# Another beginning for a three-layer interaction network: W0 staged in x, W2's low parts on VectorE, GpSimd issuing layer 0's first rows

## The chip, the core and the metric

The kernel runs on one NeuronCore of a Trainium2 chip. The metric is the device time of one execution, in microseconds (us). Five engines work side by side, each through its own instructions in order: PE (TensorE, the matmuls), DVE (VectorE), ACT (ScalarE), POOL (GpSimd) and SP (SyncE, which here only issues transfers). They wait for one another by semaphores. A transfer (DMA) is issued by SP, ACT or POOL, takes a stretch of that engine's time to issue, and lands later.

## The reference

512 samples, each with 40 embedding rows of 32 numbers, gathered from 40 tables. Three layers of 200 maps follow; per sample, with `e` the 40x32 embeddings:

```python
e = jnp.stack([tbl_0[ids[:, 0]], ..., tbl_39[ids[:, 39]]], axis=1)      # 512, 40, 32
h = e; outs = []
for i, (W, bias) in enumerate(params):                                    # three layers
    x = jnp.einsum('bhd,bmd->bhmd', h, inputs).reshape(B, -1, D)          # products of all pairs
    y = relu(jnp.einsum('oi,bid->bod', W, x) + bias[None, :, None])       # 200 maps
    if i != 2: h, direct = jnp.split(y, 2, axis=1)                        # 100 go on, 100 are output
    else:      direct = y
    outs.append(direct)
z = jnp.concatenate(outs, axis=1).sum(-1)                                 # 512, 400
h = relu(concatenate([z, dense_ctx], 1) @ W_top1 + b_top1)                # 416 -> 512
h = relu(h @ W_top2 + b_top2);  y = h @ W_top3                            # 512 -> 256 -> 1
```

## The kernel before

**Units, steps, layers.** The samples are cut into 64 units of 8 (256 columns each), two units to a block of 16 samples. A unit goes through layer 0 in 2 steps (4 and 3 tiles of 120 pair products) and through layers 1 and 2 in 8 steps each (4 tiles of 125 pair products). The list `HEAD` writes out the first steps; from the third round on a loop body repeats. In order, `HEAD` holds steps 0 and 1 (layer 0 of unit 0), 2 and 3 (layer 0 of unit 1), 4 to 11 (layer 1 of unit 0), 12 and 13 (layer 0 of unit 2), 14 to 21 (layer 1 of unit 1), 22 to 29 (layer 2 of unit 0), and so on: each later round is layer 0 of a unit, layer 1 of the one before it, layer 2 of the one before that.

**A step.** DVE multiplies (`multiply`, L397 for layer 0, L404 for the others: `x` from `hr`, the layer's input maps spread over partitions, and `e_rep`, the embeddings repeated; layer 0 reads `e_near_far`, 8 rows of embeddings). ACT rounds the product to the matmul's reduced precision (`high_part`, L475, into `xh`). DVE takes what was lost (`low_part`, L411, into `xl`), two steps behind its multiply. PE multiplies `xh` by the weights' high and low parts (L611) and `xl` by the high part (L618), and sums in PSUM. At a layer's last step ACT copies half of the sums (`take_half`, L492), DVE adds the halves (`add_halves`, L418), PE turns them over (`turn_over`, L630), ACT makes the next layer's `h` (`hidden`, L499), and SP spreads it into `hr` in 8 transfers (`load_h`, L309).

**Weights.** Each layer's weights are held as a high and a low part. W0 is the sum of two loads. W1 and W2 come in 8 chunks each, into borrowed rooms (`w_rooms`: room 0 is in `hr2`, 1 in `z`, 2 in `yraw`, 3 in `hr1`, 4 and 5 in `e_rep1`). ACT makes a chunk's high part, and its low part is a subtraction: on DVE for W1 (L432), on POOL for W2 (L268). A room is free for the next chunk when the low part is made. `e_rep1` can take embeddings (`load_e`, L302, 16 transfers) only when the chunks in rooms 4 and 5 are done.

**Embeddings.** POOL gathers a block's rows (L246, 5 indirect transfers) and writes them to a scratch tensor in HBM (L216); for block 0 SP and ACT write them. SP then loads them from there: `load_e0` is 8 rows into `e_near_far` (L294, L296), `load_e` the repeated form. Units 0 and 1 are block 0; unit 2 needs block 1.

**Order.** Nothing schedules at run time: each engine follows its program, and what stands behind a waiting instruction waits too. SP's beginning is written by hand: unit 0's rows, `e_rep0`, unit 1's rows, the last W1 chunks, `load_h(0, 0)` (layer 1, unit 0), unit 2's rows, W2 chunks as rooms come free, between them `load_e(1, 0, 1, j)` into `e_rep1`, then `load_h(0, 1)` (layer 1, unit 1).

## Time and profile before

| | |
|---|---|
| median of 3 runs | 2880.75 us (2880.22, 2880.75 and 2888.18) |
| profiled execution | 2887.84 us, of which the span of its trace is 2886.2 us |
| PE busy | 2794.4 us, 97% of the span |
| DVE busy | 2720.4 us, 94% |
| ACT busy | 1892.0 us, 66% |
| POOL busy | 535.6 us, 19% |

The span is the time from the first to the last record. A matmul's end is modelled, so a busy PE need not be a PE at its peak. [...] Only the first 5% and the last 3% of the span show anything but a full PE.

### The profile page before, as it was taken

Reading aid. Unit: us, or ns where it says so; the run is one execution under the profiler, and the core shown is the slowest. Engines: PE = TensorE matmul, PEld = TensorE weight load, DVE = VectorE, ACT = ScalarE, POOL = GpSimd, SP = SyncE. Lnnn points to the kernel's source line nnn. Section 1 sums busy time; section 2 is a strip of 40 time slices with the busy share of each in tenths; the row PEclk is TensorE's granted clock in tenths of the full one; section 3 lists DMA queues with packets and bytes.
Section 4 is the critical chain, followed back from the end, with each engine's and each line's share of the span. In section 5 each row is a group of like instructions: output and inputs, shape, how many; then the busy total and the mean of one; then the engine's idle time right before and its main releaser. Section 6 shows DMA issues by size and latency. Waiting matters only on the chain.

```text
span 2886.2 us, 63934 instructions
## 1 busy us (share of the span) xinstructions
PE 2794.4 (97%) x19048; PEld 2779.6 (96%) x19048; DVE 2720.4 (94%) x2508; ACT 1892.0 (66%) x5570; POOL 535.6 (19%) x454
## 2 busy tenths in 40 slices
PE   1699999999999999999999999999999999999998
PEld 1699999999999999999999999999999999999996
DVE  3699999999999999999999999999999999999993
ACT  2566666766766666666666676666666666676662
POOL 2697666666620000000000000000000000000000
PEclk7799999999999999999999999999999999999998
DMA  4333333333333223233233233222322322322310
GB/s 125 101 87 78 80 82 80 80 81 81 80 75 74 69 71 74 69 71 75 67 71 77 65 70 76 67 70 74 70 69 72 71 70 71 73 70 71 80 41 4
DMA packets 234433, 211.64 MB, mean 73 GB/s; under 512 B 35252, under 2 KB 231860, under 8 KB 234149
## 3 DMA queue, kind: packets, MB, share of 16 engines
q1 hardware_dynamic: 220257, 201.94, 28.6%
q0 software_dynamic: 13056, 6.46, 1.3%
q10 hardware_dynamic: 944, 1.68, 0.2%
q14 instruction: 161, 1.32, 0.1%
q8 instruction: 15, 0.25, 0.0%
HBM read 140.47 MB, written 3.93 MB: 50 GB/s over the span
## 4 chain that ended last, share of the span: by engine, by line
PE 93%; DVE 2%; SPq 2%; issue 1%; DMA 1%; POOL 1%; ACT 0%; DVEq 0%; POOLq 0%; ACTq 0%
PE ps L611 56%; PE ps L618 33%; PE ps L630 3%; DVE xl L411 1%; DVE x L404 1%; SPq L302 1%; PE ps L660 1%; POOL w L268 1%; SPq L296 1%; SPq L309 1%; PE ps L668 0%; DMA rows<-in_table,idx 0%; DMA hr<-hr 0%; DMA e_rep<-in_w 0%; DVE yraw L418 0%
## 5 line engine op out<-in xcount | busy, mean ns | idle before, releaser
L611 PE MATMUL ps<-w,xh 125*128 125x400 f32 (+1 forms) x9088 | 1882.8, 349 | 74.3 <-ACT xh L475 49.9
L475 ACT ACTIVATE xh<-x 125x1024 fp32r<-125x1024 f32 (+2 forms) x1152 | 1207.6, 1048 | 723.9 <-PE ps L618 598.5
L611 PEld LDWEIGHTS ps<-w,xh 125*128 125x128 f32 (+1 forms) x9088 | 1587.4, 190 | 75.8 <-issue 50.3
L411 DVE TENSOR_TENSOR xl<-x,xh 125x1024 fp32r<-125x1024 f32 (+2 forms) x1152 | 1392.4, 1209 | 79.0 <-PE ps L618 39.0
L404 DVE TENSOR_TENSOR x<-hr,e_rep 125x1024 f32<-125x1024 f32 x1024 | 1249.5, 1220 | 35.5 <-DMA hr<-hr 35.5
L618 PEld LDWEIGHTS ps<-w,xl 125*128 125x128 f32 (+1 forms) x9088 | 1191.9, 192 | 14.7 <-DVE xl L411 14.7
L618 PE MATMUL ps<-w,xl 125*128 125x200 f32 (+1 forms) x9088 | 1187.1, 273 | 14.1 <-DVE xl L411 14.1
L512 ACT ACTIVATE ps<-ps,bias_sb 100x32 f32<-100x32 f32 x2032 | 504.9, 249 | 0.0
L512 ACT ACTIVATION_READ_ACCUMULATOR ps<-ps,bias_sb (+1 forms) x2032 | 402.2, 198 | 0.0
L246 POOL DMA_INDIRECT rows<-in_table,idx x160 | 287.9, 1800 | 70.0 <-issue 45.9
L492 ACT ACTIVATE yraw<-ps 128x400 f32<-128x400 f32 x192 | 97.0, 505 | 175.7 <-PE ps L618 175.7
L216 POOL DMA_DIRECT2D scratch_e<-rows x248 | 137.0, 553 | 83.5 <-DMA rows<-in_table,idx 65.9
L397 DVE TENSOR_TENSOR x<-e_near_far 120x1024 f32<-120x1024 f32 (+1 forms) x128 | 138.8, 1086 | 3.3 <-DMA e_near_far<-scratch_e 3.3
L630 PE MATMUL ps<-ident,yraw 128*100 128x128 f32 x768 | 115.7, 272 | 1.5 <-DVE yraw L418 1.5
L418 DVE TENSOR_TENSOR yraw<-ps,yraw 128x400 f32<-128x400 f32 x192 | 109.2, 569 | 6.3 <-ACT yraw L492 6.3
L239 POOL TENSOR_TENSOR idx<-ids_sb,base_sb 128x5 int32<-128x5 int32 x32 | 84.7, 2646 | 68.3 <-DMA scratch_e<-rows 64.0
L630 PEld LDWEIGHTS ps<-ident,yraw 128*100 128x100 f32 x768 | 80.5, 128 | 1.9 <-DVE yraw L418 1.9
L499 ACT ACTIVATE hr<-ps,bias_sb 100x256 f32<-100x256 f32 x128 | 59.6, 466 | 7.6 <-PE ps L630 7.6
L268 POOL TENSOR_TENSOR w<-hr,w 128x800 fp32r<-128x800 f32 x3 | 15.5, 5178 | 58.2 <-ACT w L485 58.2
L485 ACT ACTIVATE w<-hr 128x800 fp32r<-128x800 f32 x3 | 2.6, 871 | 24.6 <-DMA hr<-in_w 24.6
L660 PE MATMUL ps<-z,e_near_far 104*128 104x496 f32 (+1 forms) x64 | 17.9, 434 | 0.0
L660 PEld LDWEIGHTS ps<-z,e_near_far 104*128 104x128 f32 x64 | 10.4, 208 | 6.8 <-issue 6.8
(37 smaller groups left out, 64.9 us busy)
## 6 DMA issues: line engine op xcount, KB each, us to landing
e_near_far<-scratch_e SPq DMA_DIRECT2D x512, 120.0 KB
e_rep<-scratch_e SPq DMA_DIRECT2D x512, 120.0 KB
hr<-hr SPq DMA_DIRECT2D x512, 80.0 KB
hr<-hr SPq DMA_DIRECT2D x512, 45.0 KB
e_rep<-scratch_e SPq DMA_DIRECT2D x512, 5.0 KB
scratch_e<-rows POOLq DMA_DIRECT2D x217, 16.0 KB, 2.2
rows<-in_table,idx POOLq DMA_INDIRECT x160, 5.7
e_rep<-in_w SPq DMA_DIRECT2D x4, 400.0 KB, 5.0
```

What stands on the lines that cost most here:

```text
L216: eng.dma_start(scratch[bass.ds(b * ROWS_E + f0, n), :].rearrange("f (s d) -> (f s) d", d=DIM), rows[0:n * BLOCK_B, c, :]).then_inc(writte ...
L246: pool.indirect_dma_start(rows[:, c, :], None, table, bass.IndirectOffsetOnAxis(ap=idx[:, c:c + 1], axis=0)).then_inc(landed, 16)
L397: nc.vector.tensor_tensor(o, near, e_near_far[0:K0, 1 + s.t0:1 + s.t0 + s.tiles, :], ALU.mult).then_inc(x_ready, 1)
L404: nc.vector.tensor_tensor(o, hr[l][0:K1, 0:HG, :], e_rep[s.parity][0:K1, s.q:s.q + 1, :].broadcast_to([K1, HG, UC]), ALU.mult).then_inc(x_ ...
L411: nc.vector.tensor_tensor(xl[0:s.k, s.at % LBUF, 0:s.tiles, :], x[0:s.k, s.at % XBUF, 0:s.tiles, :], xh[0:s.k, s.at % HBUF, 0:s.tiles, :]. ...
L418: nc.vector.tensor_tensor(yraw[:, s.layer, :, :], ps[:, b:b + GROUPS, 0:MAPS], yraw[:, s.layer, :, :], ALU.add)\
L475: nc.scalar.activation(xh[0:s.k, s.at % HBUF, 0:s.tiles, :], x[0:s.k, s.at % XBUF, 0:s.tiles, :], ACT.Copy).then_inc(xh_ready, 1)
L492: nc.scalar.activation(yraw[:, s.layer, :, :], ps[:, b:b + GROUPS, MAPS:2 * MAPS], ACT.Copy).then_inc(y_half[s.layer], 1)
L512: ins = nc.scalar.activation(y, y, ACT.Relu, bias=bias_sb[:, 2 * l + part:2 * l + part + 1], accum_out=z[0:HALF, l if l < 2 else 2 + part, ...
L611: nc.tensor.matmul(ps[:, acc_bank(s.layer, c), 0:2 * MAPS], xh[0:s.k, buf_h, a, c * P:(c + 1) * P], w[s.layer][0:s.k, t, :, :].rearrange(" ...
L618: mm = nc.tensor.matmul(ps[:, acc_bank(s.layer, c), 0:MAPS], xl[0:s.k, buf_l, a, c * P:(c + 1) * P], w[s.layer][0:s.k, t, 0, :], start=Fal ...
L630: mm = nc.tensor.transpose(ps[0:HALF, yt_bank(s.event_at), at:at + P], yraw[:, s.layer, c, part * HALF:(part + 1) * HALF], ident[:, :])
```

## The change

All of it lies ahead of the loop. (1) W0's two halves are staged in `x` instead of `e_rep`, one loaded by SP and one by ACT, both first. (2) ACT loads six W1 chunks at once (four before). (3) Layer 0's rows for units 0 and 1 are split: for unit 0 SP issues rows 0 to 4 and POOL rows 5 to 7, for unit 1 POOL issues all eight; DVE waits for the rows of a step and not for all. (4) PE turns unit 0's layer 0 sums over right behind step 1, where it did so behind step 3. (5) W2's low parts are made by DVE, in other rooms (`ROOMS2`), and the loads and the high parts are put in other places. (6) POOL writes block 1 to scratch behind unit 1's rows.

```diff
-ROOMS2 = [0, 1, 4, 5, 0, 1, 0, 1]
+ROOMS2 = [4, 5, 2, 0, 1, 2, 4, 5]
@@ POOL @@
             gather(0, first=True)
...
+            pool.wait_ge(scratch0_written, 16 * WRITES)
+            for r in range(5, TILES0 + 1):
+                load_e0_row(pool, 0, 0, r, e0_first[0])
             gather(1)
-
-            for c in range(CHUNKS):
-                pool.wait_ge(w2_high, c + 1)
-                nc.gpsimd.tensor_tensor(w[2][:, c * CHUNK:(c + 1) * CHUNK, 1, :], w_rooms[ROOMS2[c]],
-                                        w[2][:, c * CHUNK:(c + 1) * CHUNK, 0, :].bitcast(F32),
-                                        ALU.subtract).then_inc(w2_low, 1)
+            pool.wait_ge(x_ready, N0)
+            for r in range(TILES0 + 1):
+                load_e0_row(pool, 0, 1, r, e0_first[1 if r < 5 else 2])
+            write_block(1)
@@ SP @@
-            load_e0(0, 0, 0)
-            sp.wait_ge(w0_low, 1)
+            sp.wait_ge(scratch0_written, 16 * WRITES)
+            for r in range(5):
+                load_e0_row(sp, 0, 0, r, e0_loaded[0])
+            for c in range(6, CHUNKS):
+                sp.wait_ge(w1_low, c - 5)
+                load_w(sp, w1, c, ROOMS1[c])
             for j in range(MG):
                 load_e(0, 0, 0, j)
-            sp.wait_ge(x_ready, N0)
-            load_e0(1, 0, 1)
-            for c in range(4, CHUNKS):
-                if ROOMS1[c] in ROOMS1[:c]:
-                    sp.wait_ge(w1_low, ROOMS1.index(ROOMS1[c]) + 1)
-                load_w(sp, w1, c, ROOMS1[c])
+            for c in range(3):
+                sp.wait_ge(w1_low, ROOMS1.index(ROOMS2[c]) + 1)
+                load_w(sp, w2, c, ROOMS2[c])
             sp.wait_ge(w1_low, 4)
             load_h(0, 0)
+            for c in range(3, 5):
+                sp.wait_ge(w1_low, CHUNKS)
+                load_w(sp, w2, c, ROOMS2[c])
             sp.wait_ge(x_ready, 2 * N0)
             load_e0(2, 1, 0)
-            for c in range(4):
-                sp.wait_ge(w1_low, max(n for n in range(CHUNKS) if ROOMS1[n] == ROOMS2[c]) + 1)
+            for c in range(5, CHUNKS):
+                sp.wait_ge(w2_low, ROOMS2.index(ROOMS2[c]) + 1)
                 load_w(sp, w2, c, ROOMS2[c])
-            sp.wait_ge(w2_low, 4)
-            for c in range(4, 6):
-                load_w(sp, w2, c, ROOMS2[c])
+            sp.wait_ge(w2_low, CHUNKS)
             for j in range(MG):
                 load_e(1, 0, 1, j)
-            for c in range(6, CHUNKS):
-                sp.wait_ge(w2_low, c - 1)
-                load_w(sp, w2, c, ROOMS2[c])
             sp.wait_ge(x_ready, BEFORE)
             load_h(0, 1)
@@ PE @@
-                if p >= 2 and HEAD[p - 2].last:
+                if p == N0 - 1:
+                    turn_over(s)
+                elif p > N0 + 1 and HEAD[p - 2].last:
                     turn_over(HEAD[p - 2])
```

**The places.** On SP the stretch from unit 0's `h` to unit 1's embeddings. The names are the destination and the source of a transfer; `in_w` is a chunk of weights. Before, unit 2's rows stand behind unit 0's `hr` and W2's first six chunks behind those:

```order
L309 DMA hr<-hr 45x1x256
L294 DMA e_near_far<-scratch_e 120x1x256 [waits scratch_written,bias_loaded,x_ready]
L296 DMA e_near_far<-scratch_e 120x1x256 x7
L225 DMA hr<-in_w 128x800 [waits w1_low]
L225 DMA z<-in_w 128x800 [waits w1_low]
L225 DMA e_rep<-in_w 128x800 [waits w1_low] x2
L225 DMA hr<-in_w 128x800 [waits w2_low]
L225 DMA z<-in_w 128x800
L302 DMA e_rep<-scratch_e 120x1x256 [waits scratch0_written]
```

The same stretch of SP in the changed kernel:

```order
L230 DMA e_rep<-in_w 128x800 [waits w1_low] x2
L230 DMA yraw<-in_w 128x800 [waits w1_low]
L318 DMA hr<-hr 80x1x256 [waits h_made1,bias_loaded,w1_low]
...
L230 DMA hr<-in_w 128x800 [waits w1_low]
L230 DMA z<-in_w 128x800 [waits w1_low]
L226 DMA e_near_far<-scratch_e 120x1x256 [waits scratch_written,bias_loaded,x_ready]
L226 DMA e_near_far<-scratch_e 120x1x256 x7
L230 DMA yraw<-in_w 128x800 [waits w2_low]
L230 DMA e_rep<-in_w 128x800 [waits w2_low] x2
L311 DMA e_rep<-scratch_e 120x1x256 [waits scratch0_written,w2_low]
```

Three chunks of W2 now stand ahead of `hr`, two behind it, and the last three behind unit 2's rows, which wait for block 1 in scratch (`scratch_written`).

On DVE the stretch around the first steps of layer 1, before:

```order
L418 TENSOR_TENSOR yraw<-ps,yraw 128x400 [waits y_half0]
L432 TENSOR_TENSOR w1<-hr2,w1 128x4x200 [waits w1_high]
L432 TENSOR_TENSOR w1<-z,w1 128x4x200 [waits w1_high]
L404 TENSOR_TENSOR x<-hr1,e_rep0 125x1024 [waits h_loaded1,e_loaded0_0,xl_ready]
L404 TENSOR_TENSOR x<-hr1,e_rep0 125x1024 [waits e_loaded0_1,xl_ready]
L404 TENSOR_TENSOR x<-hr1,e_rep0 125x1024 [waits e_loaded0_2,xl_ready]
L411 TENSOR_TENSOR xl<-x,xh 125x1024 [waits x_used,xh_ready]
```

and in the changed kernel:

```order
L445 TENSOR_TENSOR w2<-hr2,w2 128x4x200 [waits w2_high]
L445 TENSOR_TENSOR w2<-z,w2 128x4x200 [waits w2_high]
L412 TENSOR_TENSOR x<-hr1,e_rep0 125x1024 [waits h_loaded1,e_loaded0_0,xl_ready]
L412 TENSOR_TENSOR x<-hr1,e_rep0 125x1024 [waits e_loaded0_1,xl_ready]
L445 TENSOR_TENSOR w2<-yraw,w2 128x4x200 [waits w2_high]
L412 TENSOR_TENSOR x<-hr1,e_rep0 125x1024 [waits e_loaded0_2,xl_ready]
L419 TENSOR_TENSOR xl<-x,xh 125x1024 [waits x_used,xh_ready]
```

W2's chunk 5 (`yraw`) now stands between the multiplies of steps 5 and 6; chunks 6 and 7 follow one step apart.

On POOL, in the changed kernel, what stands between the first gather and the write of block 1 (before, the write followed the second gather at once):

```order
L226 DMA e_near_far<-scratch_e 120x1x256 [waits scratch0_written]
L226 DMA e_near_far<-scratch_e 120x1x256 x2
L250 TENSOR_TENSOR idx<-ids_sb,base_sb 128x5
L257 DMA rows<-in_table,idx 128x32 [waits idx_ready,ids_loaded]
L257 DMA rows<-in_table,idx 128x32 x4
L226 DMA e_near_far<-scratch_e 120x1x256 [waits x_ready]
L226 DMA e_near_far<-scratch_e 120x1x256 x7
L216 DMA scratch_e<-rows 128x32 [waits gathered]
```

Eleven rows of `e_near_far` have moved from SP into POOL's queue, ahead of the write that unit 2's rows on SP wait for.

## Rows read from the trace of the kernel before

**Rows 1.** Busy time of each engine by stretch (us; x instructions)

```profile
0.00:144.00 144.00, 63.42 (x355) 62.28 (x356) 67.74 (x63) 51.45 (x111) 61.53 (x49) 0.79 0.39 113
118.00:140.00 22.00, 20.26 (x127) 20.20 (x128) 22.00 (x22) 15.42 (x44) 14.99 (x14) 0.86 0.27 58
1010.00:1443.00 433.00, 433.00 (x2987) 433.00 (x2986) 426.84 (x394) 295.32 (x876) 0.00 (x0) 1.00 0.30 71
```

**Rows 2.** Waits up to 250 us: total us, times, longest us

```profile
DVE x L404 <- DMA hr<-hr: 28.3, 2, 14.5
SPq L225 <- POOL w L268: 20.3, 1, 20.3
```

**Rows 3.** Timeline of SP's queue: start us, us, transfer, count

```profile
16.94 0.81 SPq L294 DMA_DIRECT2D e_near_far<-scratch_e  x1
17.79 5.63 SPq L296 DMA_DIRECT2D e_near_far<-scratch_e  x7
23.54 10.79 SPq L302 DMA_DIRECT2D e_rep<-scratch_e  x16
61.38 6.14 SPq L309 DMA_DIRECT2D hr<-hr  x8
74.18 0.49 SPq L225 DMA_DIRECT2D hr<-in_w  x1
97.20 11.12 SPq L302 DMA_DIRECT2D e_rep<-scratch_e  x16
109.32 23.77 SPq L309 DMA_DIRECT2D hr<-hr  x16
```

**Rows 4.** Timeline of DVE: start us, us, instruction [idle before <-releaser]

```profile
22.05 0.99 DVE L432 TENSOR_TENSOR w<-hr,w 128x800 fp32r<-128x800 f32 x1
26.30 2.09 DVE L397 TENSOR_TENSOR x<-e_near_far 120x1024 f32<-120x1024 f32 x2 [3.27 <-DMA e_near_far<-scratch_e]
69.46 3.50 DVE L404 TENSOR_TENSOR x<-hr,e_rep 125x1024 f32<-125x1024 f32 x3 [14.48 <-DMA hr<-hr]
74.01 1.22 DVE L404 TENSOR_TENSOR x<-hr,e_rep 125x1024 f32<-125x1024 f32 x1
76.28 1.22 DVE L404 TENSOR_TENSOR x<-hr,e_rep 125x1024 f32<-125x1024 f32 x1
83.57 1.22 DVE L404 TENSOR_TENSOR x<-hr,e_rep 125x1024 f32<-125x1024 f32 x1
117.33 1.22 DVE L404 TENSOR_TENSOR x<-hr,e_rep 125x1024 f32<-125x1024 f32 x1 [13.81 <-DMA hr<-hr]
```

**Rows 5.** Timeline of POOL, in the same form

```profile
18.49 1.82 POOL L246 DMA_INDIRECT rows<-in_table,idx  x1 [0.78 <-POOL idx L239]
25.40 0.94 POOL L246 DMA_INDIRECT rows<-in_table,idx  x1 [0.30 <-issue]
28.35 4.39 POOL L216 DMA_DIRECT2D scratch_e<-rows  x8 [2.00 <-DMA rows<-in_table,idx]
79.07 11.78 POOL L268 TENSOR_TENSOR w<-hr,w 128x800 fp32r<-128x800 f32 x1 [46.32 <-ACT w L485]
92.65 3.68 POOL L268 TENSOR_TENSOR w<-e_rep,w 128x800 fp32r<-128x800 f32 x2
130.67 2.93 POOL L216 DMA_DIRECT2D scratch_e<-rows  x5 [0.45 <-issue]
136.56 11.13 POOL L239 TENSOR_TENSOR idx<-ids_sb,base_sb 128x5 int32<-128x5 int32 x1 [2.95 <-DMA scratch_e<-rows]
148.50 18.15 POOL L246 DMA_INDIRECT rows<-in_table,idx  x1 [0.81 <-POOL idx L239]
```

**Rows 6.** Timeline of PE and ACT around layer 0's first sums

```profile
33.71 0.81 PE L618 MATMUL ps<-w,xl 120*128 120x200 f32 x6
60.82 0.47 ACT L499 ACTIVATE hr<-ps,bias_sb 100x256 f32<-100x256 f32 x1 [7.61 <-PE ps L630]
```

**Rows 7.** Timeline of ACT: a high part of a W2 chunk

```profile
78.04 0.87 ACT L485 ACTIVATE w<-hr 128x800 fp32r<-128x800 f32 x1 [3.60 <-DMA hr<-in_w]
```

More of the change, by code:

```diff
@@ L188, in build_tower @@
         bias_loaded = sem("bias_loaded")
-        e0_loaded = sem("e0_loaded")
+        e0_first = [sem(f"e0_first{n}") for n in range(3)]
+        e0_loaded = [sem(f"e0_loaded{q}") for q in range(N0)]
         e_loaded = [[sem(f"e_loaded{r}_{j}") for j in range(MG)] for r in range(2)]
@@ L293, in load_e0 @@
                 written(unit, half)
-                sp.dma_start(e_near_far[0:K0, 0, :], unit_rows(half, parity, 0, [[COLS, FIELDS], [0, DIST]])).then_inc(e0_loaded, 16)
-                for t in range(TILES0):
-                    sp.dma_start(e_near_far[0:K0, 1 + t, :],
-                                 unit_rows(half, parity, DIST * t, [[COLS, FIELDS], [COLS, DIST]])).then_inc(e0_loaded, 16)
+                for r in range(TILES0 + 1):
+                    load_e0_row(sp, half, parity, r, e0_loaded[0 if r <= STEPS0[0][1] else 1])
             def load_e(unit, half, parity, j):
@@ L313, in _ @@
             sp.dma_start(base_sb[:, :], base).then_inc(ids_loaded, 16)
[L314 to L318 removed]
+            load_w0(sp, w0a, w0a_st)
             sp.dma_start(bias_sb[:, :], bias).then_inc(bias_loaded, 16)
@@ L537, in run @@
                     between(line, p)
-            for c in range(4):
+            load_w0(act, w0b, w0b_st)
+            for c in range(6):
                 load_w(act, w1, c, ROOMS1[c])
+            act.wait_ge(w0_summed, 1)
+            nc.scalar.activation(w[0][0:K0, :, 0, :], w0a_st[0:K0], ACT.Copy).then_inc(w0_high, 1)
             for c in range(GATHERS):
@@ L544, in _ @@
                     write_rows(act, 0, c, FIELDS + GF * c, ROWS_E, scratch0_written)
[L545 to L546 removed]
             act.wait_ge(bias_loaded, 16)
[L548 removed]
+            for c in range(6):
                 w1_high_part(c)
[L550 to L557 removed]
+            for s in HEAD[0:N0]:
+                high_part(s)
+            for c in range(6, CHUNKS):
+                w1_high_part(c)
+            take_half(HEAD[N0 - 1])
+            hidden(HEAD[N0 - 1])
+            for c in range(3):
+                w2_high_part(c)
+            for s in HEAD[N0:2 * N0]:
+                high_part(s)
+            for c in range(3, 5):
+                w2_high_part(c)
             for p in range(2 * N0, len(HEAD)):
```

90 lines of the change are left out of this document (48 added, 42 removed).

## The prediction, on record before the changed kernel was run

> **What bounds the kernel now.** I read the busy time by stretch first [rows 1]. In the middle PE works 433.00 of 433.00 us at clock 1.00: nothing in the change touches that part, and no saving of another engine is worth anything there. In the first 144 us PE works 63.42 us, some of it at half clock, so about 80 us of waiting lie ahead of the loop, and only there can this change act. The question is then when the head ends. The waits [rows 2] name DVE waiting for `hr` (28.3 us in two waits) and SP waiting for POOL's low parts of W2 (20.3 us). The timelines show the order. DVE multiplies step 4 (layer 1, unit 0) at 69.46, after `hr` was issued from 61.38 to 67.52 [rows 3, 4], and step 14 (layer 1, unit 1) at 117.33, after 13.81 us idle [rows 4]. From step 14 on DVE and PE run without a gap, so **the start of step 14 is the end of the head**: the rest of the span, 2886.2 - 117.33 = 2768.9 us, is taken as fixed. In front of it stand, backwards, eight `hr` transfers (109.32 to 117.33 with their landing, 8.01), sixteen `e_rep` transfers (97.20, 11.12) and the first four low parts of W2 on POOL, of which the first took 11.78 us and the next two 3.68 together [rows 3, 5].
>
> **The start of the changed kernel.** Block 0 is in scratch at 16.94, when SP issues its first row [rows 3]. I leave this term where it is: the gathers on POOL are the same, and W0's preparation has left the way. ACT's three scratch writes now stand behind six chunks in ACT's queue instead of four; I allow 1 us for that in the range and nothing in the sum. Unit 0's rows: five on SP at 0.81 each end at 21.0, and with the landing of before (26.30 - 23.42 = 2.88) step 0 begins at 23.9 instead of 26.30 [rows 3, 4]. PE ended unit 0 at 34.52, 8.2 us after that multiply [rows 4, 6], so now at 32.1. Then come four short instructions (half copied, halves added, turned over, `h` made; the last took 0.47 [rows 6]); I estimate 2.4 us for all, so `h` is there at 34.5 instead of 61.29. SP meanwhile issues two W1 chunks (1.0), `e_rep0` (10.79) and three W2 chunks (1.5), which ends at 34.3, then `hr` (8.08 from issue to multiply, 61.38 to 69.46): layer 1 of unit 0 could start at 42.6 [rows 3, 4]. It does not: chunks 3 and 4 of W2, issued behind `hr` at 40.6 and 41.1, stand ahead of step 4 on DVE. With 3.86 us from issue to ACT (74.18 to 78.04), 0.87 on ACT and 0.99 on DVE for each, step 4 begins at about 47.4 [rows 3, 4, 7].
>
> **The path that I take to set the end** runs through POOL, because unit 2's rows on SP wait for block 1, W2's chunk 5 stands behind them on SP, and DVE's step 6 stands behind chunk 5.
>
> 1. POOL's rows. No row shows POOL issuing one. From below: its plain transfers took 4.39 / 8 = 0.55. From above: a quiet gather is 0.94 + 0.30 = 1.24 [rows 5]. SP pays 0.81 for such a row and 0.49 for a simple chunk [rows 3], so these are the dearer kind; I take 0.90. Three rows: 16.94 to 19.6.
> 2. POOL's `idx` addition. Such additions took 11.78 and 11.13 us where DVE was packed and 1.84 where it was idle [rows 5]. DVE makes six W1 low parts back to back (0.91 apart, from about 15.9) until 21.4, so the addition ends there, and the first gather starts at 22.4. Five gathers took 18.49 to 26.34 = 7.85 before, beside the same kind of DVE work, and take 5.9 if quiet; 6.9 gives 29.3.
> 3. Unit 1's eight rows at 0.90: 36.5. Eight writes of block 1, 4.39: 40.9. Landing between 2.00 and 2.95 [rows 5], 2.4: **43.3**.
> 4. Unit 2's eight rows on SP, 16.94 to 23.42 = 6.48: 49.8. (SP itself is ready at 41.6.)
> 5. Chunk 5: 3.86 to ACT, 0.87 there: DVE begins it at 54.6.
> 6. DVE then runs chunk 5, step 6's multiply and step 4's low part, chunk 6, the next such pair, chunk 7. A pair is 76.28 - 74.01 = 2.27 [rows 4], a chunk 0.91, the last 0.99: 7.35, so 62.0.
> 7. `e_rep1` is free only then: 11.12, to 73.1. The other condition of `hr` for unit 1, that step 11 is multiplied, comes at 62.0 + (83.57 - 76.28) + 1.22 = 70.5 [rows 4], inside it. `hr`: 8.01. Step 14 at **81.1**.
>
> 117.33 - 81.1 = **36.2 us less**. The span becomes 2850.0, and with the 1.6 us around it the profiled time 2851.6.
>
> Cost set to nothing: the eight subtractions that DVE takes over from POOL (8 us). Three lie in DVE's wait for `hr`, two in its wait for their own chunks, three are term 6; with no such cover they would be 8 us. The parting of a step's row waits and PE's early turn over cost no instruction.
>
> **Which time it is measured against.** The profiled execution took 2887.84, the three others 2880.22, 2880.75 and 2888.18: two groups about 7.4 us apart. In the middle all is packed, so the gap has to be in the head or the tail. POOL's first subtraction waited 11.78 - 1.84 = 9.9 us for a pause of DVE; where four of them slip in ahead (4 x 1.84 = 7.4) the head is that much shorter. I hold it likelier that the gap is of this kind. Then it goes with the subtractions, and the new median is near the new profile: **2851.6**, 29 us under the old median. If the gap lies elsewhere, the median falls by the whole 36.2, to 2844.5.
>
> [...] With DVE busy 22.00 of 22 us, five plain POOL transfers took 2.93, 0.59 each; at 148.50, in the packed part, a gather took 18.15 [rows 1, 5]. So the plain transfer is hardly held and the gather is. [...]
>
> **The rivals.**
> - *The gap between runs lies elsewhere*: 2841 to 2847, middle 2844.5, as above. Chance 0.22.
> - *POOL is held in its queue* by DVE. If five gathers and eight rows each cost what a slowed gather did, 1.82 + 0.31 = 2.13 [rows 5], they take 27.7 instead of 14.1: 13.6 later, 2865 (2857 to 2872). For: everything on the path stands behind POOL. Against: DVE is idle for most of 26 to 36. Chance 0.17. [...]
> - *POOL is starved, and the kernel gets slower.* The place is the second gather: three of its five transfers at 18.15 instead of 0.94 add 51.6, giving 2903. It decides from 37.8 us of delay, where the time passes 2889.4. Against: such lengths stand only in stretches where DVE never rests. Chance 0.03.
> - *The change is made and brings nothing*: the time is waited for in another place ahead of step 14, 2872 to 2889. It would take a wait of 25 us that I can't find, since `hr1`, the sums and `e_near_far` are all free early. Chance 0.04.
> - *Shorter yet*, under 2841: POOL's rows at 0.55 bring only 1.7, as SP's 41.6 then decides, so both the gap and an error of mine would be needed. Chance 0.03.
>
> **How the numbers follow.** The likeliest, 0.51: 2851.6, with its own range 2848 to 2857. Its low end is SP as the bound (-1.7) and no wait for the addition; its high end has rows at 1.24 (+2.7), gathers at 7.85 (+1.0), a chunk late by 1 in step 5 and 1 at the start. The range that leaves out 2 in 10 takes in the first rival and the near edge of the second: 2841 to 2859. About 0.3% (8.6 us) is what a measurement of this kernel can tell from no change; faster than 2872 holds 0.93, within it 0.04, slower 0.03.
>
> **What would show it.** In the new trace: step 0 at about 24, unit 1's rows on POOL ending near 36.5, unit 2's rows on SP starting near 43 and not at 41.6, chunk 5's high part near 54, `e_rep1` issued from 62, step 14 at 81. PE without a gap from there on, and POOL's rows near 0.9 each. If unit 2's rows start at 41.6, POOL was not the bound; if step 14 waits for something other than `hr`, the path is wrong. The forecast fails if POOL's plain transfers of this shape are several us long, or if a transfer's landing beside the others is far over 3.9. Three runs of the new kernel within 1 us of its profile would speak for the gap having gone.

## The result, and the profile after

| | before | after |
|---|---|---|
| median | 2887.46 us (6 runs, 2880.22 to 2888.85) | 2858.20 us (6 runs, 2855.77 to 2859.54) |
| profiled execution, its span | 2887.84, 2886.2 | 2859.03, 2857.4 |
| start of step 14 on DVE | 117.33 | 85.35 |
| rest of the span | 2768.9 | 2772.05 |

The ratio on record is 0.9904, 95% interval 0.9891 to 0.9918 (the quotient of the two medians printed here is 0.9899). The forecast was 2851.6 in a range of 2841 to 2859. The sign was right, and so was the chain from unit 2's rows to step 14; what those rows wait for was not, and the size was 7.4 us off in the profile. Of these, 4.25 lie ahead of step 14 (81.1 forecast, 85.35 found) and 3.15 behind it.

In the first 144 us PE now works 93.8 us where it worked 63.4, with a granted clock (the third number from the end, as a share of full speed; "half clock" is 0.50) of 0.91 for 0.79, and the middle is as full as before [rows 1]:

```profile
0.00:144.00 144.00, 93.84 (x564) 92.03 (x565) 106.19 (x101) 72.16 (x165) 98.24 (x80) 0.91 0.50 137
978.60:1411.60 433.00, 433.00 (x2989) 433.00 (x2988) 426.84 (x394) 295.05 (x876) 0.00 (x0) 1.00 0.29 71
```

SP's queue in the changed kernel, to be read against [rows 3]:

```profile
12.83 3.60 SPq L216 DMA_DIRECT2D scratch_e<-rows  x5
20.11 4.07 SPq L226 DMA_DIRECT2D e_near_far<-scratch_e  x5
38.74 6.13 SPq L318 DMA_DIRECT2D hr<-hr  x8
45.44 0.42 SPq L230 DMA_DIRECT2D z<-in_w  x1
45.98 6.54 SPq L226 DMA_DIRECT2D e_near_far<-scratch_e  x8
52.56 0.50 SPq L230 DMA_DIRECT2D yraw<-in_w  x1
66.04 10.79 SPq L311 DMA_DIRECT2D e_rep<-scratch_e  x16
77.38 6.01 SPq L318 DMA_DIRECT2D hr<-hr  x8
```

DVE, against [rows 4]: step 0, step 4, chunk 5 and step 14.

```profile
27.30 2.09 DVE L405 TENSOR_TENSOR x<-e_near_far 120x1024 f32<-120x1024 f32 x2 [2.86 <-DMA e_near_far<-scratch_e]
51.19 2.35 DVE L412 TENSOR_TENSOR x<-hr,e_rep 125x1024 f32<-125x1024 f32 x2
58.68 0.99 DVE L445 TENSOR_TENSOR w<-yraw,w 128x800 fp32r<-128x800 f32 x1 [5.13 <-ACT w L507]
85.35 1.23 DVE L412 TENSOR_TENSOR x<-hr,e_rep 125x1024 f32<-125x1024 f32 x1 [5.49 <-DMA hr<-hr]
```

POOL, against [rows 5], and `h` of unit 0 on ACT, against [rows 6]:

```profile
20.39 2.06 POOL L226 DMA_DIRECT2D e_near_far<-scratch_e  x3 [8.63 <-DMA scratch_e<-rows]
30.59 5.27 POOL L226 DMA_DIRECT2D e_near_far<-scratch_e  x8
35.23 4.95 POOL L216 DMA_DIRECT2D scratch_e<-rows  x8
45.11 0.19 POOL L250 TENSOR_TENSOR idx<-ids_sb,base_sb 128x5 int32<-128x5 int32 x1 [4.92 <-DMA scratch_e<-rows]
38.17 0.47 ACT L521 ACTIVATE hr<-ps,bias_sb 100x256 f32<-100x256 f32 x1 [1.35 <-PE ps L657]
```

The chain is the forecast one, in the forecast order, from unit 2's rows (45.98) over chunk 5, chunk 7, `e_rep1` and `hr` to step 14. What feeds unit 2's rows is different: block 1 was in scratch at 45.1, and SP, which had waited for `h` until 38.7, had become free only at 45.86. So SP was the later of the two, by 0.8 us. The profiles of e9 and e13 below, whose programs are the same up to step 12, show it too: SP free at 48.0 and 47.0, block 1 there at 45.4 and 46.4.

Behind step 14 the half clock takes something back. PE at steps 12 to 15 (columns as in [rows 6]):

```profile
87.76 1.14 PE L645 MATMUL ps<-w,xl 120*128 120x200 f32 x8 [2.76 <-DVE xl L419]
88.74 1.92 PE L638 MATMUL ps<-w,xh 120*128 120x400 f32 x6
93.26 2.92 PE L638 MATMUL ps<-w,xh 125*128 125x400 f32 x8
96.90 1.65 PE L638 MATMUL ps<-w,xh 125*128 125x400 f32 x8
```

The granted clock is 0.50 from 90 to 95 us, behind the wait of 2.76. Step 14's eight matmuls take 2.92 instead of 1.63 to 1.71, and step 15 starts 11.55 us after step 14's multiply on DVE; it took 10.00 before (127.33 against 117.33). That is 1.55 us. From there the two traces run 30.4 us apart through the whole middle. The other 1.5 us are lost at the end, in the stretch from the last step ahead of the top layers' wait to their last matmuls: 30.54 us (2785.19 to 2815.73) against 29.03 before (2815.60 to 2844.63), again with the clock at half behind a wait (0.50 from 2790 to 2795 us, 0.71 on average from 2790 to 2800):

```profile
2789.22 2.03 PE L645 MATMUL ps<-w,xl 125*128 125x200 f32 x8 [2.40 <-DVE xl L419]
2791.05 2.92 PE L638 MATMUL ps<-w,xh 125*128 125x400 f32 x8
2793.77 1.86 PE L645 MATMUL ps<-w,xl 125*128 125x200 f32 x8
2795.43 13.72 PE L689 MATMUL ps<-z,e_near_far 104*128 104x496 f32 x32
```

These two places hold all of the difference. From step 14's multiply to PE's step 15 it takes 9.99 or 10.00 us in the profiles of before, e4, e5, e7, e10, e15 and e16, 10.78 to 10.93 in e3, e6 and e12, 11.40 to 11.57 here and in e1, e8, e9 and e13, and 12.71 in e2. From the last step ahead of the tail's wait (2785.19 here) to the top layers' first matmul (2795.43) it takes 7.34 to 7.40 in e3, e6, e7, e12 and e13, 8.93 to 8.98 in before, e1, e2, e4, e5, e8, e10, e15 and e16, 9.76 in e9 (its wait is 3.21 us, the others' 2.4) and 10.24 here. Without both, the rest of the span is 2749.8 to 2750.3 in all sixteen profiles.

### The profile page after: what moved, and what is told of

Same layout as the page of the kernel before. It is cut to its first block, busy times and chain, and to the rows that moved or that the text cites. A ratio compares the mean times of both kernels' runs of the same rounds, so it can differ in the third digit from the quotient of the medians.

```text
span 2857.4 us, 64055 instructions
## 1 busy us (share of the span) xinstructions
PE 2796.0 (98%) x19048; PEld 2780.5 (97%) x19048; DVE 2728.0 (95%) x2516; ACT 1896.1 (66%) x5570; POOL 493.6 (17%) x457
## 3 DMA queue, kind: packets, MB, share of 16 engines
q10 hardware_dynamic: 1362, 3.17, 0.4%
## 4 chain that ended last, share of the span: by engine, by line
PE 94%; DVE 2%; SPq 1%; DMA 1%; issue 1%; ACT 0%; DVEq 0%; ACTq 0%
PE ps L638 56%; PE ps L645 34%; PE ps L657 3%; DVE xl L419 1%; DVE x L412 1%; PE ps L689 1%; SPq L318 1%; DMA x<-in_w0a 0%; SPq L311 0%; PE ps L697 0%; SPq L226 0%; DMA hr<-hr 0%; DMA yraw<-in_w 0%; DVE yraw L426 0%; DMA e_near_far<-scratch_e 0%
## 5 line engine op out<-in xcount | busy, mean ns | idle before, releaser
L257 POOL DMA_INDIRECT rows<-in_table,idx x160 | 268.0, 1675 | 67.7 <-issue 42.5
L250 POOL TENSOR_TENSOR idx<-ids_sb,base_sb 128x5 int32<-128x5 int32 x32 | 81.1, 2534 | 72.0 <-DMA scratch_e<-rows 68.7
```

Source lines behind the costliest of these rows:

```text
L257: pool.indirect_dma_start(rows[:, c, :], None, table, bass.IndirectOffsetOnAxis(ap=idx[:, c:c + 1], axis=0)).then_inc(landed, 16)
```

## The experiments

All against runs of the kernel before on the same chip; the ratios and intervals are those on record. "Step 14" is its start on DVE in the profile. Each kernel has one profile, and chance moves it: e9 and e13 have the changed kernel's program up to there, and their step 14 is at 87.13 and 86.21 against 85.35. Differences of 2 us between single profiles say little, nor do differences of 2 us between medians whose ranges overlap.

| kernel | median us (range) | ratio, interval | step 14 | span less step 14 |
|---|---|---|---|---|
| e2 low parts on DVE alone | 2884.32 (2882.07 to 2886.44) | 0.9997, 0.9987 to 1.0008 | 112.51 | 2771.7 |
| e3 early turn alone | 2874.57 (2873.55 to 2877.16) | 0.9965, 0.995 to 0.9979 | 103.68 | 2768.2 |
| e5 all rows on SP | 2863.07 (2862.32 to 2864.27) | 0.9918, 0.99 to 0.9936 | 92.68 | 2768.9 |
| e6 late turn | 2873.40 (2872.27 to 2874.08) | 0.9955, 0.9937 to 0.9972 | 102.60 | 2768.0 |
| e12 before again | 2882.21 (2880.05 to 2888.85) | 1.0002, 0.9992 to 1.0012 | 111.32 | 2768.2 |
| e4 chunks held | 2857.75 (2856.40 to 2859.30) | 0.9919, 0.9902 to 0.9935 | 85.94 | 2768.9 |
| e8 writes first | 2857.78 (2854.47 to 2859.94) | 0.9913, 0.9897 to 0.993 | 87.84 | 2770.5 |
| e10 four chunks early | 2856.09 (2855.96 to 2856.84) | 0.9907, 0.989 to 0.9923 | 85.48 | 2768.9 |
| e15 chunks after the writes | 2856.63 (2855.76 to 2858.36) | 0.991, 0.9894 to 0.9927 | 87.92 | 2768.8 |
| e9 filler at step 12 | 2859.18 (2857.94 to 2860.18) | 0.9915, 0.9899 to 0.9932 | 87.13 | 2771.3 |
| e13 filler at the end | 2856.50 (2855.73 to 2859.80) | 0.9911, 0.9898 to 0.9925 | 86.21 | 2769.0 |
| e1 chunks ahead of rows | 2853.52 (2853.35 to 2854.38) | 0.9903, 0.9887 to 0.992 | 81.26 | 2770.4 |
| e7 other rooms | 2849.58 (2848.07 to 2850.32) | 0.9889, 0.9873 to 0.9906 | 78.71 | 2767.7 |
| e16 rooms, chunks after | 2849.23 (2848.24 to 2851.80) | 0.9889, 0.9872 to 0.9905 | 77.39 | 2769.2 |

### Which part of the change brings the gain

**e2**, the kernel before with only W2's low parts moved:

```diff
@@ POOL @@
-            for c in range(CHUNKS):
-                pool.wait_ge(w2_high, c + 1)
...
-                                        ALU.subtract).then_inc(w2_low, 1)
@@ DVE, in the loop over p @@
+                if 0 <= p - 2 * N0 - 3 < CHUNKS:
+                    w2_low_part(p - 2 * N0 - 3)
```

> The kernel before with one part of the change: W2's eight low parts on DVE, one behind each of eight steps, everything else as it was. Theory one (POOL's first subtraction waits for DVE's pause, and that wait is what splits the runs of before into 2880.5 and 2888): the 17.3 us from 79.07 to 96.36 shrink to about 8, step 14 starts 8 to 10 us earlier, the time is 2877 to 2880, and the runs lie within 2 to 3 us of one another. Theory two (the whole gain of the change is the subtraction leaving POOL): 2858. Theory three (the gap between runs comes from elsewhere, as from PE's clock): the median falls, but the runs still form two groups some 7 us apart.

None of the three theories has this number: the time is that of before, in one band of 4.4 us that spans the gap between the two groups. Step 14 came 4.8 us earlier than in the first profile, but no earlier than in the second one (e12, 111.32). That POOL's leaving brings the gain by itself is refuted.

**e3**, the kernel before with only the early turn over (on ACT and DVE the half, its sum and `h` move up with it), and `load_h(0, 0)` moved ahead of unit 1's rows on SP. On PE:

```diff
-                if p >= 2 and HEAD[p - 2].last:
+                if p == N0 - 1:
+                    turn_over(s)
+                elif p > N0 + 1 and HEAD[p - 2].last:
```

> The kernel before with another part alone: unit 0's sums of layer 0 are turned over right behind step 1, and SP issues layer 1's hr for unit 0 before unit 1's rows. If the head's path decides, step 4 starts near 63 instead of 69.5 (unit 1's rows now wait 6 us behind hr), step 14 starts some 6 us earlier, and the time falls by about 6. If POOL's subtractions alone decide, nothing changes (within 2 us).

It brings 7 us by the medians on its chip (2881.82 to 2874.57), as expected.

**e6**, the changed kernel with the turn over behind step 3 again (and ACT's `hidden` behind unit 1's high parts), and **e5**, the changed kernel with all eleven rows back on SP (of the edit, unit 1's eight are shown):

```diff
@@ e6, PE @@
-                if p == N0 - 1:
-                    turn_over(s)
-                elif p > N0 + 1 and HEAD[p - 2].last:
+                if p >= 2 and HEAD[p - 2].last:
@@ e5, SP, behind e_rep0 @@
+            sp.wait_ge(x_ready, N0)
+            for r in range(TILES0 + 1):
+                load_e0_row(sp, 0, 1, r, e0_first[1 if r < 5 else 2])
```

> The changed kernel with unit 0's sums turned over behind step 3 again. h comes some 15 us later (behind PE's step 3 at 53 instead of 38), hr behind it, and W2's chunks 3 to 7 stand behind hr on SP: step 14 near 99 and the time 13 to 15 us above the changed kernel, 2872. If unit 0's h is not on the path: within 2 us of 2858.

> The changed kernel with layer 0's rows of units 0 and 1 all issued by SP, unit 1's between e_rep0 and W2's first chunks. If SP's queue is what the head waits for (unit 2's rows started at 45.98, when SP came free at 45.9, with block 1 in scratch at 45.1), three rows more ahead of step 0 cost 2.4 and eight more ahead of hr cost 5 to 6.5: step 14 near 93, the time 7 to 9 us above the changed kernel, 2866. If POOL's queue was the bound, taking eleven rows off it gives time back: at or under 2858.

Without the early turn the changed kernel loses 15 us, without the rows on POOL 5 (2873.40 and 2863.07 against 2858.20); step 14 was expected near 99 and 93 and is at 102.60 and 92.68. Alone the turn is worth 7: the parts lean on one another, since each shortens one queue ahead of unit 2's rows and the later queue decides.

### The two groups of runs before

**e12** is the kernel before, unchanged, profiled once more.

> The kernel before, profiled a second time, unchanged. Its runs fall into two groups 7 us apart, near 2881 and near 2888, and its first profile was of the upper one. If this profile falls in the lower group: the theory of the prediction (GpSimd's first subtraction, 11.78 us in the first profile, gets in within one pause of VectorE) shows it at 4 us or less and step 14 at about 110 instead of 117.33; the rival has step 14 at 117 here too, and the 7 us somewhere between it and the end of the program. If it falls in the upper group again, it shows step 14 at 117 and says nothing of the gap.

It fell in the lower group (2881.15). POOL's subtractions in this profile:

```profile
79.93 1.91 POOL L268 TENSOR_TENSOR w<-hr,w 128x800 fp32r<-128x800 f32 x1 [47.45 <-ACT w L485]
81.81 2.90 POOL L268 TENSOR_TENSOR w<-z,w 128x800 fp32r<-128x800 f32 x1
84.66 5.69 POOL L268 TENSOR_TENSOR w<-e_rep,w 128x800 fp32r<-128x800 f32 x2
```

The first took 1.91 us where it had taken 11.78 [rows 5]. DVE, in the same stretch:

```profile
80.77 2.15 DVE L411 TENSOR_TENSOR xl<-x,xh 125x1024 fp32r<-125x1024 f32 x1 [1.03 <-ACT xh L475]
82.84 2.94 DVE L404 TENSOR_TENSOR x<-hr,e_rep 125x1024 f32<-125x1024 f32 x1
85.70 2.89 DVE L411 TENSOR_TENSOR xl<-x,xh 125x1024 fp32r<-125x1024 f32 x1
88.52 2.91 DVE L404 TENSOR_TENSOR x<-hr,e_rep 125x1024 f32<-125x1024 f32 x1
```

Here DVE happened to wait 1.03 us for ACT from 79.74 to 80.77, and POOL's subtraction began inside that wait, at 79.93. From then on the two ran beside one another and both were slower: DVE's three instructions from 82.84 on took 2.9 us each instead of 1.22, and POOL's second to fourth subtractions 2.90 and twice 2.85 instead of 1.87 and twice 1.84. In the first profile DVE had no such wait; POOL's subtraction, begun at 79.07, ended at 90.85, 1.8 us into the pause that DVE entered at 89.07. So it is a race for one short wait. The first four ended at 90.35 instead of 96.33, SP sent `e_rep1` at 91.22 instead of 97.20, and step 14 came at 111.32 instead of 117.33. The spans are 6.7 us apart (2879.5 and 2886.2). Of 67 runs of the kernel before, 20 lie from 2885.8 to 2890.3, 47 from 2878.8 to 2882.9 and none between; the ten runs of e2, whose POOL makes no subtraction, lie evenly from 2882.1 to 2886.4. So the gap was this race, as the prediction held likelier, and the changed kernel no longer has it (its six runs lie within 3.8 us). It also means that of the 29.3 us between the medians in the table above, some 6 are the luck of which group the old median fell in: against the lower group (2881) the change is worth 23. The prediction had "29 us under the old median", and its old median, 2880.75, was one of the lower group. The 29.3 of the table is not that number come true.

### Why the start is late

**e8** puts ACT's writes to scratch ahead of W0's high part again. **e4** lets ACT issue W1's chunks only when W0 has landed. **e10** loads four chunks at first and two behind the writes. **e15** issues those two only when the writes have landed. e8 has of e15 only the moved high part; e10 has all but the wait for the writes, with the high part behind the two chunks:

```diff
@@ e4, ACT @@
             load_w0(act, w0b, w0b_st)
+            act.wait_ge(w0_loaded, 32)
             for c in range(6):
@@ e15, ACT @@
-            for c in range(6):
+            for c in range(4):
                 load_w(act, w1, c, ROOMS1[c])
-            act.wait_ge(w0_summed, 1)
-            nc.scalar.activation(w[0][0:K0, :, 0, :], w0a_st[0:K0], ACT.Copy).then_inc(w0_high, 1)
             for c in range(GATHERS):
...
+            act.wait_ge(w0_summed, 1)
+            nc.scalar.activation(w[0][0:K0, :, 0, :], w0a_st[0:K0], ACT.Copy).then_inc(w0_high, 1)
+            act.wait_ge(scratch0_written, 16 * WRITES)
+            for c in range(4, 6):
+                load_w(act, w1, c, ROOMS1[c])
```

> The changed kernel with ScalarE's three writes to scratch put ahead of its high part of W0 again, as in the kernel before; all loads stay. This parts the two ways in which the early loads can delay the start: by ScalarE's queue (the writes stand behind W0, which lands late) or by the DMA engines (everything in flight is slow). If the queue alone: the writes go out at 12.9 with SP's, land near 17, and SP's first row is at 17 to 17.5 instead of 20.11; time about 2855. If the full DMA engines delay the writes too: SP's own five writes, issued from 12.83, land at about 19 as well, the first row stays within 1 us of 20.1, and the time stays within 1.5 us of 2858.

> The changed kernel with one wait more: ScalarE issues W1's first six chunks only when W0 has landed. Theory one (the chunks' 2.4 MB, issued right behind W0, share the DMA engines with it, and W0's late landing at 14.3 us is what holds ScalarE's three writes to scratch until 16.0 and so the first row of unit 0 until 20.11): W0 lands at 8 to 9 us, ScalarE's high part of it is done before the gathers have landed, the writes go out near 13, and SP's first row is at 17 to 18 as before the change (16.94); step 14 follows 2 to 3 us earlier than 85.35, and the time is about 2855.5. Theory two (W0 is slow by itself, 120 partitions in pieces of 5.6 KB read with a stride, and the chunks do it no harm): W0 lands at 12 or later, the first row stays at 20 or goes later, since the chunks too now land later (VectorE's six low parts end past 23 and push step 0), and the time stays at 2858 or rises by up to 3.

> The changed kernel with only four of W1's chunks loaded at the beginning, as in the kernel before; the other two are issued behind ScalarE's writes to scratch, and W0's high part follows them. Theory one (the start is late since 3.8 MB instead of 2.95 MB are in flight while the gathers and the writes go, and the gathers take 6.9 instead of 5.7 us and the writes 3.2 instead of 1.5): with 2.95 MB again SP's first row is at 17 to 18 instead of 20.11, and step 14 about 2.5 us before 85.35; time about 2855.5. Theory two (it is W0 in strided pieces ahead of everything, not the number of bytes): the first row stays at 19.5 or later, and the time stays within 1.5 us of 2858.

> The changed kernel with four chunks of W1 at the beginning as before, ScalarE's writes to scratch ahead of W0's high part, and the other two chunks issued only when all of block 0's writes have landed. In the runs so far the first row of unit 0 stays at 19.4 to 20.3 us whenever 3.8 MB have been issued by 15 us, whichever queue they are on and in whichever order. Theory one (the full DMA engines delay the gathers and the writes' landing: 3.7 us from SP's last write to its first row instead of 1.1 before): here the same 2.95 MB are ahead of the writes as in the kernel before, the engines have little in flight from 15 us on, and the first row is at 17 to 17.5; step 14 comes 2 to 3 us earlier and the time is 2855 to 2856. Theory two (the writes land late for another reason, W0's strided pieces or its split over two queues): the first row stays at 19 or later and the time at 2856 to 2858.

The first row went out at 20.32, 19.41, 19.66 and 18.29 (20.11, 20.42 and 20.20 in the changed kernel, e9 and e13). ACT's queue by itself was not the cause: ACT's writes, which the changed kernel issues at 16.00, went out at 13.56 in e8, and the first row came no earlier. The stretches of the trace (as in [rows 1]; the last two columns are the DMA engines' share and GB/s) show the engines full. The changed kernel:

```profile
5.00:15.00 10.00, 0.00 (x0) 0.00 (x0) 0.66 (x1) 1.28 (x1) 5.46 (x7) 1.00 1.01 276
15.00:18.00 3.00, 0.00 (x0) 0.00 (x0) 1.56 (x2) 1.78 (x2) 0.00 (x0) 1.00 0.72 255
```

The kernel before, first with W1's chunks in flight and then while block 0's writes land:

```profile
3.00:6.00 3.00, 0.00 (x0) 0.00 (x0) 0.00 (x0) 0.00 (x0) 0.19 (x1) 1.00 1.05 398
15.00:18.00 3.00, 0.00 (x0) 0.00 (x0) 1.01 (x2) 2.88 (x3) 0.66 (x3) 1.00 0.13 19
```

And e15:

```profile
15.00:18.00 3.00, 0.00 (x0) 0.00 (x0) 1.57 (x2) 2.08 (x2) 0.00 (x0) 1.00 0.28 56
```

W0 (two loads of 656 KB) and six chunks of 400 KB keep the engines at a share of 1.01 until 15 us and 0.72 until 18, where four chunks had left them at 0.13. SP's row waits 3.7 us for the writes, 2.8 in e15 and 1.8 in e16 (first row 17.69), 1.1 before. As an estimate, two chunks more are 0.82 MB, at 276 GB/s 3.0 us, against the 3.17 that were missing. The runs show less: e15 came between its theories (17 to 17.5, or 19 and later). It differs from e8 in the two late chunks alone, and its first row is 2.0 us earlier. The gathers still take 6.7 us to land in e10 and e15 (medians; 5.7 before), and 4.2 in e4, whose chunks go out only from 9.71; there SP's writes, beside the chunks, take 4.0. And the bytes only change places. In e15 the two late chunks share the engines with unit 0's rows, POOL's three rows land in 5.5 us instead of 3.5, step 0 is at 29.31 instead of 27.30, and step 14 comes no earlier (87.92). So the bytes in flight are shown to make up more than half of the delay (1.8 in e15 and 2.4 in e16, of 3.2 us); the rest was not parted. With the changed kernel's rooms no order that was tried made the head shorter by it.

### Where 3 us behind step 14 went

**e9** and **e13** are the changed kernel with matmuls whose results nobody uses, 14 ahead of step 12's wait for `xl`, or 12 ahead of the wait near the end (there into bank 0 of `ps`):

```diff
+                for n in range(fill):
+                    nc.tensor.matmul(ps[:, 4, 0:2 * MAPS], w[0][0:K0, 0, 0, 0:P],
+                                     w[0][0:K0, n % TILES0, :, :].rearrange("p h n -> p (h n)"),
+                                     start=True, stop=True, skip_group_check=True)
                 pe.wait_ge(xl_ready, s.n + 1)
```

> The changed kernel with fourteen matmuls more, which compute nothing that is used (W0's own first columns by W0's rows of 400, into a bank of layer 2 that is cleared later), ahead of step 12's wait for its low part, where TensorE stands idle for 2.76 us and from where its granted clock falls to 0.50 for 5 us. At full clock each takes 0.20 us, so they fill about 2.8 us. Theory one (3 us of the missing gain are the half clock after this wait, 1.56 of them at steps 12 to 15 and the rest by the phase that it leaves to the end of the program): the clock stays at 1.00 from 85 to 95 us, step 14's eight matmuls take 1.7 instead of 2.92 us, step 15 begins 1.5 us earlier than 96.90, and the time falls by 1.5 to 3 us, to 2855 to 2856.5. Theory two (the clock falls there whatever TensorE does, or it falls later instead): the half clock is met elsewhere, and the time stays within 1 us of 2858 or rises by up to 1.

> The changed kernel with twelve matmuls more near the end, which compute nothing that is used, ahead of the wait for the low part two steps before the top layers, where TensorE stands idle for 2.40 us (2786.8 to 2789.2) and then runs at half clock for 5 us in one profile and for none in another. Theory one (the time between step 14 and the end is longer than before by what the half clock takes in this place; whether it is met is chance, and it is this that spreads the runs from 2855.8 to 2859.5): the eight second matmuls take 1.04 us here instead of 2.03, the next eight 1.63 instead of 2.92, the profile is 2 to 3 us shorter from there on, and the median falls to 2855.5 to 2856.5 with a narrower spread. Theory two (the half clock is only put off to the tower's matmuls, as the first filler put it off by 5 us): the tower's 32 matmuls take 14.5 us or more instead of 13.7, and the time stays within 1 us of 2858.

In the changed kernel the trace has the wait of 2.76 us (87.76) and the clock at 0.50 from 90 to 95 us, and eight matmuls of 125x400 take 1.65 us at full clock (96.90), 0.21 each. In e9 the fourteen fillers take 2.70 us, 0.19 each. The clock is 1.00 from 85 to 95 us (0.91 and 0.50 in its two halves without the filler) and falls later, behind the next wait (0.50 from 96 to 98):

```profile
86.63 2.70 PE L642 MATMUL ps<-w 120*128 120x400 f32 x14
94.31 0.64 PE L661 MATMUL ps<-ident,yraw 128*100 128x128 f32 x4 [1.84 <-DVE yraw L426]
94.71 2.37 PE L638 MATMUL ps<-w,xh 125*128 125x400 f32 x8
96.88 1.86 PE L649 MATMUL ps<-w,xl 125*128 125x200 f32 x8
```

Step 15 (98.53) is 11.40 us behind step 14's multiply, against 11.55: nothing gained. That the filler kept the clock up is not shown, though. e13 has no filler here and waits the same 2.76 us, and its profile looks the same, with the clock at 1.00 from 84 to 94 us and the half clock behind the next wait (0.50 from 95 to 96):

```profile
88.63 1.14 PE L652 MATMUL ps<-w,xl 120*128 120x200 f32 x8 [2.76 <-DVE xl L419]
93.39 0.65 PE L664 MATMUL ps<-ident,yraw 128*100 128x128 f32 x4 [1.84 <-DVE yraw L426]
93.79 2.75 PE L644 MATMUL ps<-w,xh 125*128 125x400 f32 x8
```

In e10 the half clock comes earlier, right behind the wait (0.50 from 88 to 90 us, 1.99 us for the first eight matmuls), it is over by step 14's (1.00 from 92 us on, 1.71), and step 15 is only 10.00 us behind the multiply. So what costs time is where the half clock falls, and that differs from profile to profile.

In e13 the half clock is gone where the filler stands (1.00 from 2785 to 2800 us):

```profile
2787.53 2.34 PE L632 MATMUL ps<-w 120*128 120x400 f32 x12
2790.11 1.14 PE L652 MATMUL ps<-w,xl 125*128 125x200 f32 x8 [0.24 <-DVE xl L419]
2791.09 1.65 PE L644 MATMUL ps<-w,xh 125*128 125x400 f32 x8
2793.45 13.49 PE L696 MATMUL ps<-z,e_near_far 104*128 104x496 f32 x32
```

The stretch to the top layers' last matmuls takes 27.47 us instead of 30.54 (2786.06 to 2813.53). But the median fell by 1.7 only and the ranges overlap, and the spread did not narrow as theory one had it. So this place costs up to 3.1 us in an execution; how often was not settled. In the profiles of e3, e6, e7 and e12 it costs nothing without a filler (in e7 1.14, 1.65 and 13.49 for the same three groups), so one profile does not show that the filler did it.

### Taking out the chain that was left

**e1** loads W2's chunks 5 to 7 ahead of unit 2's rows (two loops on SP change places). **e7** gives chunks 6 and 7 the rooms of chunks 3 and 4, so that `e_rep1` is free after chunks 0 and 1, and loads half of it ahead of chunks 6 and 7 and half behind unit 2's rows:

```diff
@@ e7 @@
-ROOMS2 = [4, 5, 2, 0, 1, 2, 4, 5]
+ROOMS2 = [4, 5, 2, 0, 1, 2, 0, 1]
@@ SP @@
+            sp.wait_ge(w2_low, 3)
+            load_w(sp, w2, 5, ROOMS2[5])
+            for j in range(4):
+                load_e(1, 0, 1, j)
+            for c in range(6, CHUNKS):
+                sp.wait_ge(w2_low, c - 2)
+                load_w(sp, w2, c, ROOMS2[c])
             sp.wait_ge(x_ready, 2 * N0)
             load_e0(2, 1, 0)
...
-            for j in range(MG):
+            for j in range(4, MG):
                 load_e(1, 0, 1, j)
```

> The changed kernel with W2's chunks 5 to 7 loaded ahead of unit 2's eight rows in SP's queue; nothing else is moved. In the changed kernel SP gives its 6.54 us to the rows first (45.98), chunk 5 is issued at 52.56 and lands at 57.77, and VectorE stands 5.13 us for it ahead of step 6. Theory one (e_rep1 comes free when VectorE has taken chunk 7's low part, and nothing else is late there): chunk 5 is issued when the third low part is done (46.2), VectorE never waits for it, its last low part ends near 61 instead of 66.0, e_rep1 and hr go out 5 us earlier, and step 14 is at about 80.3 instead of 85.35; the time falls by 5 us, give or take 1.6 us that the half clock can add or give back: 2853. Theory two (hr's own landing or the transfers in flight decide): step 14 moves by under 2 us and the time stays within 2 us of 2858. If unit 2's rows, now out at 47.7 to 54.2, were too late for step 12, step 12 would wait; its place is at 75.5, so neither theory expects it.

> The changed kernel with W2's last two chunks in the rooms of chunks 3 and 4 (hr1 and z, free again after their low parts) instead of in e_rep1, so that e_rep1 is free once chunks 0 and 1 are taken (45 us), and with e_rep1's sixteen loads cut in two around chunks 6 and 7 and unit 2's rows. Theory one (step 14 stands on the chain chunk 5 to 7, then e_rep1's 11 us, then hr's 8 us, all in series on SP's queue): taking e_rep1 out of it leaves SP's work itself, about 31 us from 45.9, so that hr lands at 76 to 78 and step 14 follows at once, 8 us earlier than 85.35; the time is about 2850, or down to 2848 if TensorE keeps its full clock over the shorter wait. Theory two (the saving is lost since z, hr1 and hr's loads wait for one another, or the condition of the seventh step 11 sets hr): step 14 not before 82, time 2855 or more.

Both came close to theory one (80.3 and 2853; hr landed by 78 and 2850): step 14 at 81.26 and 78.71, medians 4.7 and 8.6 under the changed kernel's, with ranges that do not touch its own. These are the only variants that are clearly faster. In e7 `e_rep1` is on SP from 47.13 and from 60.10:

```profile
47.13 5.41 SPq L311 DMA_DIRECT2D e_rep<-scratch_e  x8
60.10 5.38 SPq L311 DMA_DIRECT2D e_rep<-scratch_e  x8
70.70 23.78 SPq L318 DMA_DIRECT2D hr<-hr  x16
```

**e16** joins the edits of e7 and e15 (diffs above).

> A kernel meant to be faster than both: the same beginning together with W2's last two chunks in the rooms of chunks 3 and 4 (2849.6 alone). If the start comes 2.5 us earlier and nothing in the chain to step 14 takes it back, 2847; if SP's queue still waits for unit 0's hidden maps and these for TensorE at half clock, 2848 to 2850.

It is no faster than e7 by its runs, though in its profile step 14 is 1.3 us earlier. TensorE at half clock ahead of unit 0's hidden maps is not shown: the clock is 0.99 to 1.00 from 29 to 40 us in this profile. The same holds for e7 with e10's beginning and thirty fillers in PE's early waits (2848.80, 2847.90 to 2851.45), and for e7 with e10's beginning and e13's filler (2849.60, 2848.07 to 2852.06); 2845 to 2847 and 2846 to 2847 had been hoped for. About 2849 is the best that was found, with the rooms alone.

## Why the prediction was off

Four terms of the sum failed. The start was put at nothing and cost 3.2 us. Unit 0's `h` came 0.9 us later still, which made SP's queue the bound and not POOL's. Chunk 5's landing was 1.35 us too short. And the rest of the span was "taken as fixed" and came 3.15 us longer. That 2858.20 still lies inside the range is luck: the range took in "the first rival and the near edge of the second", POOL held by DVE, and that was not what happened. The likeliest case's own range, 2848 to 2857, was missed.

**Right.** The chain from unit 2's rows on, and its sizes: rows 6.54 (6.48), chunk 5 to `e_rep1` 7.36 (7.35), `hr` 7.97 (8.01). The head ends with step 14. The gap goes with POOL's subtractions (e12), so the median is near the profile; the rival at 2844.5 falls. POOL is neither held nor starved in its plain transfers: eight rows in 5.27, 0.66 each, under the 0.90 taken, with DVE busy for 2.98 of the 5.27; and at 61.95, with DVE busy throughout, six plain writes took 3.52, 0.59 each. All of DVE's instructions in these two stretches are TENSOR_TENSOR, so of POOL beside other DVE instructions they show nothing. Two of the signs failed besides the times below: PE has gaps behind step 14 (2.76 and 0.64 us), and of the five other runs two, not three, lie within 1 us of the profile.

**The start (3.2 us).** "Block 0 is in scratch at 16.94 ... I leave this term where it is", with 1 us allowed in the range. It was 20.11. The prediction looked at ACT's queue and at POOL's gathers, which are the same, and not at what the added loads do to the DMA engines under them. The first gather was issued 1.1 us earlier (5.01, before 6.07), but the gathers landed in 6.9 instead of 5.7 us and SP's writes in 3.2 instead of 1.5. e8 gains nothing by freeing ACT's queue, and e15 and e16, which have e8's order too, bring back 1.8 and 2.4 us of the 3.2 by taking bytes away. Where the rest comes from stays open.

**Unit 0's `h` (0.9 more), and which queue decides.** Step 0 was forecast at 23.9 and came at 27.30; the landing of its rows took 3.1 instead of 2.88. PE then took 9.0 us from the multiply to its last matmul of unit 0, where 8.2 was carried over. Its second group of step 0, before and in the changed kernel, at a granted clock of 1.00 in both:

```profile
31.56 1.20 PE L618 MATMUL ps<-w,xl 120*128 120x200 f32 x8
32.56 1.86 PE L645 MATMUL ps<-w,xl 120*128 120x200 f32 x8
```

`h` was forecast at 34.5 and there at 38.64. So SP was ready for unit 2's rows at 45.86, not at 41.6, and item 3's "**43.3**" for block 1 in scratch was 45.1. The prediction named POOL's queue as the path that sets the end; here SP's did. In POOL's chain the late start was taken back by the shorter rows and by an `idx` addition that was not held (0.41 us at 22.27), so that the writes ended at 40.18 for the forecast 40.9; but then it took 4.9 us instead of 2.4 until block 1 was in scratch. On that addition the prediction also misread its rows: of its three lengths, 11.78 and 1.84 us are subtractions of 128x800, and a 128x5 addition with nothing beside it took 0.19 (at 4.96). Rows on SP started at 45.98: 2.7 late in all.

**Chunk 5 (1.35 us).** "3.86 to ACT" was 5.2 (52.56 to 57.8), DVE began it at 58.68, not 4.8 after the rows' end but 6.2. Why stays open. The 3.86 was read in a like place, behind eight rows on SP, and the DMA engines were as busy there (share 0.84, 269 GB/s) as here (0.81, 253 GB/s). In e13, e9, e8 and e15, with the same order on SP, the chunk took 4.9, 4.9, 5.4 and 6.0. e1, which takes the rows from in front of it, gives 4.1 us of step 14 back. The remaining 0.2 is SP's step from `e_rep1` to `hr` (11.34 for 11.12). 2.7 + 1.35 + 0.2 = 4.25.

**The rest of the span (3.15 us).** "2768.9 us, is taken as fixed." Over the sixteen profiles it is 2767.7 to 2772.05. The half clock behind two of PE's waits makes the difference, and this profile was unlucky at both: 1.55 us at the first and some 1.5 at the second. Even before lay 1.2 above the shortest. The prediction had rows with a clock of 0.79 and 0.86 [rows 1] and did not ask how much it varies. That the fillers did not lower the median for certain leaves open how much of the difference of the medians is this.

## What to carry to other kernels

The loads that were moved forward here were not free although their queue was idle: the first row came 3.2 us later, and with two chunks held back 1.8 to 2.4 of these came back. So add up the bytes ahead of the first transfer that something waits for, at the rate which the trace shows for that kind of load (276 or 398 GB/s in this case). Where two queues feed one transfer, follow both to their sources: the late start stood ahead of both queues here, SP was free at 45.86 us and block 1 in scratch at 45.1, and the smaller path was no reserve. And where a time falls in two groups, as by 6.7 us here, look for an instruction whose length differs between them (1.91 or 11.78 us here), with a second profile from the other group.
